# State-space loop: four of 32 first-half units move from VectorE to TensorE, and the skip additions from TensorE to GpSimd

## The chip, the cores and the metric

One Trainium2 chip, one of its cores. The metric is the device time of one execution of the whole program in microseconds (us). Engines: PE is TensorE (matrix multiply), DVE is VectorE, ACT is ScalarE, POOL is GpSimd, SP is SyncE, which issues the DMAs.

## What is computed

Four batches of 512 tokens by 512 channels go through attention, a feed-forward block, latent attention, the feed-forward block again, a state-space layer, a quantised linear layer, grouped attention and the linear layer again, each added to the residual. The change touches the recurrence of the state-space layer only:

```python
dt = jax.nn.softplus(ts @ W_dt.T + b_dt)
A = -jnp.exp(A_log.astype(jnp.float32))
def step(state, inp):
    dt_t, B_t, C_t, u_t = inp
    dA = jnp.exp(dt_t[..., None] * A)
    state = state * dA + (dt_t * u_t)[..., None] * B_t[:, None, :]
    y = jnp.einsum('bdn,bn->bd', state, C_t)
    return (state, y)
y = ys.transpose(1, 0, 2) + x * D
y = y * jax.nn.silu(gate)
```

There are 1024 inner channels (8 blocks of 128) and 16 states n for each. The skip is `x * D`.

## The kernel before, in words

Channels lie on the 128 partitions, time (512) along the free axis. The loop's piece of work is a **unit**: one block j of 128 channels and two states n, so 128x1024 elements. Units are numbered u = 0 to 63 in a batch; four of them, k = u % 4, make a group q = u // 4. Groups 0 to 7 are the first half (states 0 to 7 of blocks 0 to 7), groups 8 to 15 the second (states 8 to 15 of the same blocks). The loop runs once per batch, four times in all. The order on each engine is written out by hand in `scan_tensor`, `scan_scalar`, `scan_gpsimd`, `scan_vector` and `scan_sync`; engines meet by semaphores only, and each works through its own list in order.

For a unit:

- **drive** (POOL, L1528): `xs * B` into one of five slots (slot u % 5, the one named xn for u % 5 = 2, arena for the others). It waits until the unit five before has left its slot: for an even one until PE has turned it, for an odd one until PE has added it up.
- **decays** (ACT, L1484, two instructions of 128x511): `exp(dt * A)` into PSUM banks 0 to 3, two for even and two for odd units. They wait for the scan of unit u-2; where VectorE left its state in those banks (odd units), for the weighting of u-2, and a short L1481 restores a column.
- **scan** (DVE, L1583): the recurrence over time.
- Even units (`on_tensor`): the state stays in its slot. PE **turns** it (`turn`, L1355, 8 transposes into banks 4 and 5), ACT **copies** it out (`copy_turned`, L1466, two of 128x512), and PE **adds** it into bank 6 through diagonal matrices that hold C (`add_turned`, L1365, 8 matmuls of 128x128, 16 in the records).
- Odd units: the state lands in the decay banks, DVE **weights** it with C (L1590, 128x1024), and PE adds it into bank 6 (`add_weighted`, L1375, two matmuls of 128x512 with the identity, four in the records).

A group begins with the skip: PE puts `x * D` (made by ACT before, L1417, held in y) into bank 6 by a matmul with the identity (L1390), after bank 6 has been read out. In the first half the read-out is ACT's `keep` (L1458), a copy of bank 6 into y(j). In ACT's list `keep(q-1)` stands behind the decays of unit 4q+1 and ahead of the decays of unit 4q+2 and the copies of unit 4q. In the second half y(j) goes back into bank 6 in the skip's place, and DVE reads out (`read_out`, L1575). From unit 49 on PE also does half of the output projection between the units (L1313).

The diagonals for k = 0 and k = 2 lie in the memory of `crep` rows 0, 1, 4 and 5; ACT makes those of the first half (L1451, in units 1 and 3), POOL those of the second (L1510, behind the drives of units 34 and 36). SP reloads `brep` and `crep` between the halves. The tile `xT` (4 x 512 a partition) holds the layer's normalised input; its last reader is the gate projection (L1293), before the loop.

Of the kernel before, what the change touches and what calls it, by code (L numbers as in the profile page):

```python
# [28 lines left out]
NT = S // P  # L29
# [23 lines left out]
class Memory:  # L53
# [153 lines left out]
    def state(self, u):  # L207

        return self.unit(u) if on_tensor(u) or on_gpsimd(u) else self.decay(u)
# [11 lines left out]
def on_gpsimd(u):  # L221
    return False


def held_upto(u):

    return sum(1 for x in range(u + 1) if on_gpsimd(x))


def summed_upto(u):  # L230

    return (u + 1) // 2


def swept_upto(u):

    return summed_upto(u) - held_upto(u)


class Signals:  # L240


    def __init__(self, once, each):
# [86 lines left out]
        self.held_weighted = sem("held_weighted")  # L330
# [943 lines left out]
def scan_tensor(pe, m, s):  # L1274
# [73 lines left out]
    def turn(u):  # L1348
        pe.wait_ge(s.scanned, u + 1)
        for x in range(2):  # L1350
            n = u + x
            if n >= 2:
                pe.wait_ge(s.state_copied, n - 1)
            for t in range(NT):
                mm = pe.transpose(m.bank[:, 4 + x, t * P:(t + 1) * P], m.unit(u)[:, x, t * P:(t + 1) * P], m.ident[:, :])  # L1355
            mm.then_inc(s.state_turned, 1)

    def add_turned(u):
        k = u % 4
        pe.wait_ge(s.diagonals, 2 * (u // (4 * NM)) + k // 2 + 1)  # L1360
        for x in range(2):
            n = u + x
            pe.wait_ge(s.state_copied, n + 1)
            for t in range(NT):
                mm = pe.matmul(m.bank[:, 6, t * P:(t + 1) * P], m.turned[n % 4][:, t * P:(t + 1) * P],  # L1365
                               m.diagonals(k)[:, x, t, :], start=False, stop=False)
            mm.then_inc(s.state_added, 1)

    def add_weighted(u):
        if on_gpsimd(u):  # L1370
            pe.wait_ge(s.held_weighted, held_upto(u))
        else:
            pe.wait_ge(s.weighted, swept_upto(u))
# [6 lines left out]
    for q in range(2 * NM):  # L1380
        half, j = divmod(q, NM)
        for k in range(4):
# [28 lines left out]
def scan_scalar(act, m, s):  # L1411
# [43 lines left out]
    def keep(j):  # L1455

        act.wait_ge(s.summed, 2 * (j + 1))
        act.activation(m.y(j), m.bank[:, 6, :], ACT.Copy).then_inc(s.y_kept, 1)  # L1458

    def copy_turned(u):  # L1460
        for x in range(2):
            n = u + x
# [5 lines left out]
    for q in range(2 * NM):  # L1468
        half, j = divmod(q, NM)
        for k in range(4):  # L1470
# [5 lines left out]
            if u >= 2:  # L1476
                if on_tensor(u - 2) or on_gpsimd(u - 2):
# [18 lines left out]
def scan_gpsimd(pool, m, s):  # L1496

    def weight(u):
        k = u % 4
        pool.wait_ge(s.scanned, u + 1)  # L1500
        pool.wait_ge(s.rep_c[k], 16 * (u // (4 * NM) + 1))
        pool.tensor_tensor(m.unit(u), m.unit(u), m.crep[:, 2 * k:2 * k + 2, :],
                           ALU.mult).then_inc(s.held_weighted, 1)

    def diagonal(k):

        n = 8 + 2 * k
        pool.wait_ge(s.state_added, 4 * (NM - 1) + k + 2)
# [3 lines left out]
        one.then_inc(s.diagonals, 1)  # L1512
# [7 lines left out]
    for u in range(units):  # L1520
# [5 lines left out]
        if u >= 5:  # L1526
            pool.wait_ge(*((s.state_turned, u - 5 + 2) if on_tensor(u - 5) else (s.summed, summed_upto(u - 5))))
        pool.tensor_tensor(m.unit(u), m.xs[:, j, :].unsqueeze(1).to_broadcast([P, 2, S]),  # L1528
                           m.brep[:, 2 * k:2 * k + 2, :], ALU.mult).then_inc(s.driven, 1)
        if u in (4 * NM + 2, 4 * NM + 4):  # L1530
            diagonal(u - 4 * NM - 2)
        if u >= 2 and on_gpsimd(u - 2):
            weight(u - 2)


def scan_vector(dve, m, s):
# [36 lines left out]
    def read_out(j):  # L1573
        dve.wait_ge(s.summed, 2 * (NM + j + 1))
        dve.tensor_tensor(m.y(j), m.bank[:, 6, :], m.gate[:, j, :], ALU.mult).then_inc(s.y_made, 1)  # L1575

    for q in range(2 * NM):
        half = q // NM
        for k in range(4):
# [7 lines left out]
            if not on_tensor(u) and not on_gpsimd(u):  # L1587
# [12 lines left out]
def scan_sync(sp, m, s, rows):  # L1600
# [4 lines left out]
    for half in range(2):  # L1605
# [640 lines left out]
```

## Time and profile before

| what | us |
|---|---|
| median of 3 runs | 3616.01 (3610.55 to 3619.65) |
| the profiled execution's own time | 3623.53 |
| its span in the profile | 3621.8 |
| mean granted clock of TensorE | 0.957 of full |
| `keep` (L1458), 32 times: first and last start | 551.0 and 2850.5 |

The page gives each engine's busy time over the whole span. The other views used are: windows (busy time of every engine between two moments, with the granted clock of TensorE), the timeline (instructions in order of time, those of one line merged, with the idle time of the engine ahead of them and what ended it in square brackets) and the groups by line. Starts are counted from the beginning of the span. The first batch's loop runs from 535 to 732 us; in the other three the distances between the `keep`s are the same to 0.02 us.

### The profile page before, as it was taken

How to read it: one execution, taken by the hardware profiler on the slowest of the kernel's cores; microseconds unless marked ns; L12 is line 12 of the kernel's file. 1: busy time of each engine (PE TensorE's matmuls, PEld its weight loads, DVE VectorE, ACT ScalarE, POOL GpSimd, SP SyncE). 2: the span in 40 equal slices, each digit the busy share in tenths (PEclk: the TensorE clock that was granted, in tenths of full speed). 3: DMA queues.
4: the chain of work that ended last, by engine and by line, in shares of the span. 5: the costliest groups of instructions: out<-in, count | busy, mean ns of one | idle time of the engine just before them, and what ended most of it. 6: DMA issues, size and time to landing. Idle time of an engine off the chain costs nothing.

```text
span 3621.8 us, 46051 instructions
## 1 busy us (share of the span) xinstructions
PE 3288.6 (91%) x17140; PEld 1665.7 (46%) x17184; DVE 2322.3 (64%) x3061; ACT 1654.4 (46%) x3015; POOL 1092.1 (30%) x828
## 2 busy tenths in 40 slices
PE   7979899999988989999789899997898898999999
PEld 3432336654423356544233566442244654544554
DVE  4558469956373699573644996646548975474564
ACT  1525457524354476243453763343627633342533
POOL 0079328710200188201000783010006840101010
PEclk9999999998989999989899999999999998998999
DMA  6030010031200010222000112220001113112020
GB/s 195 15 100 1 1 36 36 1 118 49 75 11 1 7 43 22 87 80 75 11 1 1 35 36 81 86 75 11 2 0 36 36 41 90 29 55 82 13 60 13
DMA packets 138676, 158.06 MB, mean 44 GB/s; under 512 B 49885, under 2 KB 99801, under 8 KB 138329
## 3 DMA queue, kind: packets, MB, share of 16 engines
q1 hardware_dynamic: 137977, 154.70, 13.5%
q8 instruction: 143, 2.34, 0.3%
q14 instruction: 76, 0.62, 0.1%
q10 hardware_dynamic: 480, 0.39, 0.0%
HBM read 101.43 MB, written 11.27 MB: 31 GB/s over the span
## 4 chain that ended last, share of the span: by engine, by line
PE 76%; DVE 8%; ACT 7%; issue 5%; DMA 2%; SPq 1%; ACTq 0%; DVEq 0%
PE banks L653 8%; PE banks L636 7%; PE banks L604 6%; PE banks L1365 6%; PE banks L1375 5%; PE banks L1142 4%; DVE row_max L709 3%; PE banks L1293 3%; PE banks L1280 3%; PE banks L824 3%; PE banks L983 3%; PE banks L1195 3%; PE banks L424 3%; ACT arena L772 2%; PE banks L1132 2%
## 5 line engine op out<-in xcount | busy, mean ns | idle before, releaser
L772 ACT ACTIVATE arena<-banks 128x512 f32<-128x512 f32 (+1 forms) x1216 | 652.0, 577 | 598.1 <-PE banks L639 378.5
L709 DVE TENSOR_REDUCE row_max<-banks 128x1 f32<-128x384 f32 (+4 forms) x960 | 739.9, 793 | 255.2 <-PE banks L607 170.4
L403 POOL TENSOR_SCALAR ln_rstd<-ln_mean_var 128x1 f32<-128x1 f32 x112 | 42.3, 378 | 1864.4 <-DVE ln_mean_var L359 1864.4
L604 PE MATMUL banks<-arena 96*128 96x128 bf16 (+2 forms) x1504 | 474.5, 365 | 87.9 <-DVE arena L1039 41.2
L1528 POOL TENSOR_TENSOR arena<-arena 128x1024 f32<-128x1024 f32 x204 | 477.9, 2366 | 132.8 <-PE banks L1375 93.0
L636 PE MATMUL banks<-arena 128*128 128x512 bf16 (+4 forms) x1524 | 450.8, 336 | 58.6 <-ACT arena L772 21.5
L1484 ACT ACTIVATE banks<-arena,A 128x511 f32<-128x511 f32 x512 | 330.5, 679 | 60.2 <-DVE arena L1583 50.4
L653 PE MATMUL banks<-arena 128*32 128x512 f32 (+3 forms) x3072 | 326.5, 498 | 0.9
L604 PEld LDWEIGHTS banks<-arena 96*128 96x128 bf16 (+1 forms) x1536 | 146.7, 103 | 385.6 <-DVE row_max L709 219.1
L434 ACT ACTIVATE xT<-banks 128x512 f32<-128x512 f32 x144 | 84.9, 597 | 477.4 <-PE banks L415 477.4
L1365 PE MATMUL banks<-arena 128*128 128x128 f32 x2048 | 258.3, 279 | 45.2 <-ACT arena L1466 45.2
L1365 PEld LDWEIGHTS banks<-arena 128*128 128x128 f32 x2048 | 242.4, 193 | 112.3 <-issue 111.4
L636 PEld LDWEIGHTS banks<-arena 98*128 98x128 bf16 (+1 forms) x1536 | 149.5, 99 | 270.4 <-ACT arena L772 153.9
L1583 DVE TENSOR_TENSOR_SCAN banks<-banks,arena 128x1024 f32<-128x1024 f32 x104 | 236.7, 2276 | 0.0
L1583 DVE TENSOR_TENSOR_SCAN arena<-banks,arena 128x1024 f32<-128x1024 f32 x100 | 228.0, 2280 | 10.0 <-ACT banks L1484 10.0
L465 DVE TENSOR_TENSOR x_res<-x_res,banks 128x512 f32<-128x512 f32 x128 | 87.6, 684 | 223.1 <-PE banks L983 94.4
L607 PE MATMUL banks<-maskS,identb 128*128 128x128 bf16 x1024 | 221.0, 240 | 0.0
L639 PE MATMUL banks<-maskT,identb 128*128 128x128 bf16 x1024 | 201.3, 223 | 0.0
L1375 PE MATMUL banks<-arena,ident 128*128 128x512 f32 x416 | 196.5, 595 | 2.6 <-DVE arena L1590 2.6
L1181 DVE SCALAR_TENSOR_TENSOR arena<-banks,b,arena 128x512 f32<-128x512 f32 (+1 forms) x88 | 66.0, 750 | 186.8 <-PE banks L1142 186.6
L1142 PE MATMUL banks<-arena,V 128*128 128x512 f32 (+1 forms) x352 | 164.9, 594 | 5.5 <-ACT arena L1162 5.5
L453 POOL TENSOR_TENSOR x_res<-x_res,bias_rows 128x512 f32<-128x512 f32 x96 | 118.6, 1268 | 151.3 <-DMA x_res<-x_mid 137.6
(206 smaller groups left out, 5098.7 us busy)
## 6 DMA issues: line engine op xcount, KB each, us to landing
arena<-arena SPq DMA_DIRECT2D x312, 128.0 KB
arena<-state_rows SPq DMA_DIRECT2D x48, 512.0 KB, 3.8
arena<-in_W_inT SPq DMA_DIRECT2D x8, 2048.0 KB, 10.8
arena<-in_W_outT SPq DMA_DIRECT2D x4, 2048.0 KB, 10.9
arena<-in_x SPq DMA_DIRECT2D x4, 1024.0 KB, 5.9
arena<-in_wq SPq DMA_DIRECT2D x4, 1024.0 KB, 5.4
arena<-in_wk SPq DMA_DIRECT2D x4, 1024.0 KB, 9.2
arena<-in_wv SPq DMA_DIRECT2D x4, 1024.0 KB, 11.2
```

The lines of the kernel that those rows point to most:

```text
L604: mm = pe.matmul(bank[:, at], a.q(GRP * hg + g)[0:a.rows[0]][:, qt * P:(qt + 1) * P], a.k(GRP * hg + g)[0:a.rows[0]][:, 0:tile.width], sta ...
L607: mm = pe.matmul(bank[:, at.stop - P:at.stop], m.identb[:, :], m.maskS[:, :], start=False, stop=True)
L636: mm = pe.matmul(m.bank[:, a.second_bank(i), at], a.k(GRP * hg + g)[0:a.rows[1]][:, kt * P:(kt + 1) * P], a.q(GRP * hg + g)[0:a.rows[1]][: ...
L653: mm = pe.matmul(m.bank[32 * g:32 * g + 32, a.value_bank, lo:S], a.v(GRP * hg + g, kt), a.probs[:, (n2 * hg + x) % SLOTS, tile.columns(g)] ...
L709: dve.tensor_reduce(m.mx[:, hg % 2, v:v + a.pair * tile.heads], scores, AX.X, ALU.max).then_inc(a.maxed, 1)
L772: act.activation(a.probs[:, i % SLOTS, tile.all()], m.bank[:, a.second_bank(i), tile.all()], ACT.Exp, scale=a.scale).then_inc(a.exped, 1)
L1142: pe.matmul(m.bank[0:w, 1 + 2 * z + j % 2, :], m.V1[:, z * INTER + j * P:z * INTER + j * P + w], m.pT, start=True, stop=True).then_inc(f.h ...
L1365: mm = pe.matmul(m.bank[:, 6, t * P:(t + 1) * P], m.turned[n % 4][:, t * P:(t + 1) * P], m.diagonals(k)[:, x, t, :], start=False, stop=False)
L1375: mm = pe.matmul(m.bank[:, 6, :], m.ident[:, :], m.unit(u)[:, x, :], start=False, stop=(u % 4 == 3 and x == 1))
L1484: one = act.activation(m.decay(u)[:, x, 1:S], m.dt[:, j, 1:S], ACT.Exp, scale=m.A[:, j, n:n + 1])
L1528: pool.tensor_tensor(m.unit(u), m.xs[:, j, :].unsqueeze(1).to_broadcast([P, 2, S]), m.brep[:, 2 * k:2 * k + 2, :], ALU.mult).then_inc(s.dr ...
L1583: dve.tensor_tensor_scan(m.state(u).rearrange("p j n -> p (j n)"), m.decay(u).rearrange("p j n -> p (j n)"), m.unit(u).rearrange("p j n -> ...
```

## The change

1. `on_tensor(u)` is also true for u % 8 == 5 in the first half: units 5, 13, 21 and 29 of each batch are turned by PE, copied by ACT and added through diagonals, and their weighting by DVE and the two matmuls of 128x512 go.
2. Their diagonals (k = 1) are made by POOL behind the drive of unit 1, in rows 0 and 1 of xT.
3. In the first half the skip matmul on PE goes. Unit 4q's first matmul starts bank 6 anew instead.
4. `keep(j)` copies bank 6 into row 2 + j % 2 of xT, and POOL adds that to y(j), which holds the skip (`add_skip`, 128x512), behind the drive of unit 4j+10. From j = 2 `keep` waits for the addition two before it.
5. In the second half PE's matmul of y(j) waits for that addition. Counts of the semaphores are worked out by `turned_upto`, `turned_rows` and `swept_upto`. `on_gpsimd`, `held_upto` and POOL's `weight`, which no unit used, go.

```diff
-def on_tensor(u):
-
-    return u % 2 == 0
+def on_tensor(u):
+
+    return u % 2 == 0 or (u < 4 * NM and u % 8 == 5)
+
+
+def turned_upto(u):
+
+    return sum(1 for x in range(u + 1) if on_tensor(x))
+
+
+def turned_rows(u):
+
+    return 2 * (turned_upto(u) - 1)
...
     def diagonals(self, k):
 
+        if k == 1:
+            return self.xT[:, 0:2, :].rearrange("p x (t n) -> p x t n", t=NT)
         return self.crep[:, 2 * k:2 * k + 2, :].rearrange("p x (t n) -> p x t n", t=NT)
...
     def add_turned(u):
         k = u % 4
-        pe.wait_ge(s.diagonals, 2 * (u // (4 * NM)) + k // 2 + 1)
+        if k == 1:
+            pe.wait_ge(s.more_diagonals, 1)
+        else:
+            pe.wait_ge(s.diagonals, 2 * (u // (4 * NM)) + k // 2 + 1)
         for x in range(2):
-            n = u + x
+            n = turned_rows(u) + x
             pe.wait_ge(s.state_copied, n + 1)
             for t in range(NT):
                 mm = pe.matmul(m.bank[:, 6, t * P:(t + 1) * P], m.turned[n % 4][:, t * P:(t + 1) * P],
-                               m.diagonals(k)[:, x, t, :], start=False, stop=False)
+                               m.diagonals(k)[:, x, t, :], start=(u < 4 * NM and k + x + t == 0), stop=False)
             mm.then_inc(s.state_added, 1)
...
             if k == 0:
                 if q >= 1:
                     pe.wait_ge(*((s.y_kept, q) if q - 1 < NM else (s.y_made, q - NM)))
-                pe.wait_ge((s.skipped, s.y_kept)[half], j + 1)
-                pe.matmul(m.bank[:, 6, :], m.ident[:, :], m.y(j), start=True, stop=False)
+                if half:
+                    pe.wait_ge(s.skipped, NM + j + 1)
+                    pe.matmul(m.bank[:, 6, :], m.ident[:, :], m.y(j), start=True, stop=False)
...
     def keep(j):
 
-        act.wait_ge(s.summed, 2 * (j + 1))
-        act.activation(m.y(j), m.bank[:, 6, :], ACT.Copy).then_inc(s.y_kept, 1)
+        act.wait_ge(s.summed, swept_upto(4 * j + 3))
+        if j >= 2:
+            act.wait_ge(s.skipped, NM + j - 1)
+        act.activation(m.xT[:, 2 + j % 2, :], m.bank[:, 6, :], ACT.Copy).then_inc(s.y_kept, 1)
...
+    def add_skip(j):
+        pool.wait_ge(s.y_kept, j + 1)
+        pool.tensor_tensor(m.y(j), m.y(j), m.xT[:, 2 + j % 2, :], ALU.add).then_inc(s.skipped, 1)
...
+        if u == 1:
+            pool.wait_ge(s.c_copied, 1)
+            pool.wait_ge(s.gates, NM)
+            diagonal(1, 2).then_inc(s.more_diagonals, 1)
...
+        if u >= 10 and u % 4 == 2 and u < 4 * NM + 10:
+            add_skip((u - 10) // 4)
```

TensorE's list from the turn of unit 4 (group 1) to the turn of unit 6, before:

```order
L1355 MATMUL banks<-ident,arena 128x128 [waits state_copied,scanned]
L1355 MATMUL banks<-ident,arena 128x128 x3
L1355 MATMUL banks<-ident,arena 128x128 [waits state_copied]
L1355 MATMUL banks<-ident,arena 128x128 x3
L1390 MATMUL banks<-arena,ident 128x512 [waits skipped,y_kept]
L1365 MATMUL banks<-arena 128x128 [waits state_copied,diagonals]
L1365 MATMUL banks<-arena 128x128 x3
L1365 MATMUL banks<-arena 128x128 [waits state_copied]
L1365 MATMUL banks<-arena 128x128 x3
L1375 MATMUL banks<-arena,ident 128x512 [waits weighted]
L1375 MATMUL banks<-arena,ident 128x512
L1355 MATMUL banks<-ident,arena 128x128 [waits state_copied,scanned]
```

and now, from the adds of unit 4 on (L1353 turns, L1366 adds, L1373 adds a weighted unit):

```order
L1366 MATMUL banks<-arena 128x128 [waits state_copied,diagonals,y_kept]
L1366 MATMUL banks<-arena 128x128 x3
L1366 MATMUL banks<-arena 128x128 [waits state_copied]
L1366 MATMUL banks<-arena 128x128 x3
L1353 MATMUL banks<-ident,arena 128x128 [waits state_copied,scanned]
L1353 MATMUL banks<-ident,arena 128x128 x3
L1353 MATMUL banks<-ident,arena 128x128 [waits state_copied]
L1353 MATMUL banks<-ident,arena 128x128 x3
L1366 MATMUL banks<-xT,arena 128x128 [waits state_copied,more_diagonals]
L1366 MATMUL banks<-xT,arena 128x128 x3
L1366 MATMUL banks<-xT,arena 128x128 [waits state_copied]
L1366 MATMUL banks<-xT,arena 128x128 x3
```

The skip's row is gone, and unit 5's two matmuls of 128x512 have become a turn and the adds that wait for ScalarE's copies of it; behind these come the turn and the adds of unit 6 as before.

ScalarE's list from `keep(0)` to `keep(1)`, before (L1458 is `keep`, L1484 decays, L1466 copies of a turned unit):

```order
L1458 ACTIVATE arena<-banks 128x512 [waits summed]
L1484 ACTIVATE banks<-arena,A 128x511 [waits scanned]
L1484 ACTIVATE banks<-arena,A 128x511
L1466 ACTIVATE arena<-banks 128x512 [waits state_added,state_turned] x2
L1481 ACTIVATE banks<-minus_half 128x2 [waits weighted]
L1484 ACTIVATE banks<-arena,A 128x511 x2
L1484 ACTIVATE banks<-arena,A 128x511 [waits scanned,dt_made]
L1484 ACTIVATE banks<-arena,A 128x511
L1466 ACTIVATE arena<-banks 128x512 [waits state_added,state_turned] x2
L1481 ACTIVATE banks<-minus_half 128x2 [waits weighted]
L1484 ACTIVATE banks<-arena,A 128x511 x2
L1458 ACTIVATE arena<-banks 128x512 [waits summed]
```

and now (each line is one further down):

```order
L1459 ACTIVATE xT<-banks 128x512 [waits summed]
L1485 ACTIVATE banks<-arena,A 128x511 [waits scanned]
L1485 ACTIVATE banks<-arena,A 128x511
L1467 ACTIVATE arena<-banks 128x512 [waits state_added,state_turned] x2
L1485 ACTIVATE banks<-arena,A 128x511 [waits scanned]
L1485 ACTIVATE banks<-arena,A 128x511
L1467 ACTIVATE arena<-banks 128x512 [waits state_added,state_turned] x2
L1485 ACTIVATE banks<-arena,A 128x511 [waits scanned,dt_made]
L1485 ACTIVATE banks<-arena,A 128x511
L1467 ACTIVATE arena<-banks 128x512 [waits state_added,state_turned] x2
L1482 ACTIVATE banks<-minus_half 128x2 [waits weighted]
L1485 ACTIVATE banks<-arena,A 128x511 x2
```

The copies of unit 5 are new, behind the decays of unit 7, which wait for unit 5's scan and not for its weighting.

## Rows read from the trace of the kernel before

**Rows 1.** The page, part 1: busy time of each engine, share of the span.
```profile
PE 3288.6 (91%) x17140; PEld 1665.7 (46%) x17184; DVE 2322.3 (64%) x3061; ACT 1654.4 (46%) x3015; POOL 1092.1 (30%) x828
```

**Rows 2.** Windows: stretch, length, busy PE, PEld, DVE, ACT, POOL, clock, DMA share, GB/s.
```profile
562.20:573.40 11.20, 10.19 (x61) 7.12 (x60) 11.13 (x7) 7.86 (x16) 9.41 (x4) 1.00 0.00 0
640.40:652.50 12.10, 10.49 (x59) 6.88 (x57) 11.93 (x7) 6.93 (x15) 11.36 (x5) 1.00 0.00 1
```

**Rows 3.** Timeline of VectorE, units 8, 9, 10 and 12: start, duration, instruction.
```profile
558.55 2.28 DVE L1583 TENSOR_TENSOR_SCAN arena<-banks,arena 128x1024 f32<-128x1024 f32 x1
560.75 2.27 DVE L1583 TENSOR_TENSOR_SCAN banks<-banks,arena 128x1024 f32<-128x1024 f32 x1
...
564.20 2.28 DVE L1583 TENSOR_TENSOR_SCAN arena<-banks,arena 128x1024 f32<-128x1024 f32 x1
...
569.84 2.28 DVE L1583 TENSOR_TENSOR_SCAN xn<-banks,xn 128x1024 f32<-128x1024 f32 x1
```

**Rows 4.** Timeline of TensorE and ScalarE, from `keep(1)` to `keep(2)`.
```profile
561.96 1.04 PE L1355 MATMUL banks<-ident,arena 128*128 128x128 f32 x8
...
562.16 0.60 ACT L1458 ACTIVATE arena<-banks 128x512 f32<-128x512 f32 x1 [2.10 <-PE banks L1375]
...
562.65 1.29 ACT L1484 ACTIVATE banks<-arena,A 128x511 f32<-128x511 f32 x2
...
562.83 1.11 PE L1390 MATMUL banks<-arena,ident 128*128 128x512 f32 x2
...
563.88 1.07 ACT L1466 ACTIVATE arena<-banks 128x512 f32<-128x512 f32 x2
...
564.61 2.02 PE L1365 MATMUL banks<-arena 128*128 128x128 f32 x16 [0.67 <-ACT arena L1466]
...
566.47 1.88 PE L1375 MATMUL banks<-arena,ident 128*128 128x512 f32 x4
...
568.18 1.04 PE L1355 MATMUL banks<-ident,arena 128*128 128x128 f32 x8
...
568.82 1.09 ACT L1466 ACTIVATE arena<-banks 128x512 f32<-128x512 f32 x2 [0.95 <-PE banks L1355]
...
569.56 2.02 PE L1365 MATMUL banks<-arena 128*128 128x128 f32 x16 [0.34 <-ACT arena L1466]
...
571.42 1.88 PE L1375 MATMUL banks<-arena,ident 128*128 128x512 f32 x4
...
573.34 0.60 ACT L1458 ACTIVATE arena<-banks 128x512 f32<-128x512 f32 x1 [1.99 <-PE banks L1375]
```

**Rows 5.** Timeline: the first and the eighth `keep`, and the first read-out.
```profile
550.98 0.60 ACT L1458 ACTIVATE arena<-banks 128x512 f32<-128x512 f32 x1 [2.17 <-PE banks L1375]
...
629.25 0.60 ACT L1458 ACTIVATE arena<-banks 128x512 f32<-128x512 f32 x1 [1.44 <-PE banks L1375]
...
640.43 0.69 DVE L1575 TENSOR_TENSOR arena<-banks,arena 128x512 f32<-128x512 f32 x1 [0.56 <-PE banks L1375]
```

**Rows 6.** Group 0: the windows around the clock's rise, then the timeline.
```profile
540.00:542.00 2.00, 2.00 (x5) 0.92 (x5) 1.97 (x3) 1.97 (x5) 2.00 (x1) 0.51 0.00 0
542.00:544.00 2.00, 2.00 (x18) 1.76 (x16) 2.00 (x2) 2.00 (x6) 2.00 (x2) 1.00 0.00 0
...
539.92 1.92 PE L1390 MATMUL banks<-arena,ident 128*128 128x512 f32 x2
540.50 1.06 ACT L1466 ACTIVATE arena<-banks 128x512 f32<-128x512 f32 x2
...
545.29 1.04 PE L1355 MATMUL banks<-ident,xn 128*128 128x128 f32 x8
546.48 1.05 ACT L1466 ACTIVATE arena<-banks 128x512 f32<-128x512 f32 x2
```

**Rows 7.** GpSimd: an addition of 128x512 (groups by line), the drives of units 14 and 15.
```profile
L453 POOL TENSOR_TENSOR x_res<-x_res,bias_rows 128x512 f32<-128x512 f32 x96 | 118.6, 1268 | 151.3 <-DMA x_res<-x_mid 137.6
...
568.50 4.67 POOL L1528 TENSOR_TENSOR arena<-arena 128x1024 f32<-128x1024 f32 x2 [1.49 <-PE banks L1375]
```

More of the change, by code:

```diff
@@ L207, in state @@
     def state(self, u):
-        return self.unit(u) if on_tensor(u) or on_gpsimd(u) else self.decay(u)
+        return self.unit(u) if on_tensor(u) else self.decay(u)
     def diagonals(self, k):
+        if k == 1:
+            return self.xT[:, 0:2, :].rearrange("p x (t n) -> p x t n", t=NT)
         return self.crep[:, 2 * k:2 * k + 2, :].rearrange("p x (t n) -> p x t n", t=NT)
 def on_tensor(u):
-    return u % 2 == 0
[L221 to L232, printed above, removed]
+    return u % 2 == 0 or (u < 4 * NM and u % 8 == 5)
[3 more added lines that the diff above has]
+    return 2 * (turned_upto(u) - 1)
 def swept_upto(u):
-    return summed_upto(u) - held_upto(u)
+    return u + 1 - turned_upto(u)
 class Signals:
@@ L1476, in scan_scalar @@
             if u >= 2:
[L1477 removed]
+                if on_tensor(u - 2):
                     act.wait_ge(s.scanned, u - 1)
@@ L1496, in scan_gpsimd, with diagonal @@
 def scan_gpsimd(pool, m, s):
[L1498 to L1508, printed above, removed]
+    def diagonal(k, n):
         for x in range(2):
@@ L1511, in diagonal @@
                                      m.cT[:, :, n + x:n + x + 1].to_broadcast([P, NT, P]), ALU.mult)
-        one.then_inc(s.diagonals, 1)
+        return one
+    def add_skip(j):
+        pool.wait_ge(s.y_kept, j + 1)
+        pool.tensor_tensor(m.y(j), m.y(j), m.xT[:, 2 + j % 2, :], ALU.add).then_inc(s.skipped, 1)
     for j in range(NM):
@@ L1526, in scan_gpsimd @@
         if u >= 5:
-            pool.wait_ge(*((s.state_turned, u - 5 + 2) if on_tensor(u - 5) else (s.summed, summed_upto(u - 5))))
+            pool.wait_ge(*((s.state_turned, turned_rows(u - 5) + 2) if on_tensor(u - 5) else (s.summed, swept_upto(u - 5))))
         pool.tensor_tensor(m.unit(u), m.xs[:, j, :].unsqueeze(1).to_broadcast([P, 2, S]),
                            m.brep[:, 2 * k:2 * k + 2, :], ALU.mult).then_inc(s.driven, 1)
+        if u == 1:
+            pool.wait_ge(s.c_copied, 1)
+            pool.wait_ge(s.gates, NM)
+            diagonal(1, 2).then_inc(s.more_diagonals, 1)
         if u in (4 * NM + 2, 4 * NM + 4):
-            diagonal(u - 4 * NM - 2)
-        if u >= 2 and on_gpsimd(u - 2):
-            weight(u - 2)
+            again = u - 4 * NM - 2
+            pool.wait_ge(s.state_added, turned_rows(4 * (NM - 1) + again) + 2)
+            diagonal(again, 8 + 2 * again).then_inc(s.diagonals, 1)
+        if u >= 10 and u % 4 == 2 and u < 4 * NM + 10:
+            add_skip((u - 10) // 4)
 def scan_vector(dve, m, s):
@@ L1586, in scan_vector @@
                                    ALU.add).then_inc(s.scanned, 1)
-            if not on_tensor(u) and not on_gpsimd(u):
+            if not on_tensor(u):
                 dve.wait_ge(s.scanned, u + 1)
```

14 lines of the change are left out of this document (5 added, 9 removed).

## The prediction

> **What bounds the kernel now.** I read first the page: TensorE is busy for 91% of the span, VectorE for 64% [rows 1]. That is an average over stages, and the change touches one only: the first half of the state-space loop, 32 units in 8 groups of four (q = 0 to 7), run once in each of the 4 batches. So I read that stage by windows of one group: in 11.2 us VectorE is busy for 11.13, TensorE for 10.19, ScalarE for 7.86, GpSimd for 9.41 [rows 2]. VectorE looks like the bound, and a VectorE saving like a gain. VectorE's own timeline says what a unit costs it: a unit turned by TensorE holds it from 558.55 to 560.75, 2.20 us, and a unit that it weights itself from 560.75 to 564.20, 3.45 us. A group takes two of each, so the start moves from 558.55 to 569.84, 11.29 us [rows 3].
>
> But there is a second clock here. ScalarE's copy of the finished sum (`keep`, L1458) starts at 562.16 and again at 573.34 [rows 4]: 11.18 us, not 11.29. From the first `keep` at 550.98 to the eighth at 629.25 there are 7 steps of 11.18, and ScalarE's wait for TensorE before it shrinks from 2.17 to 1.44 [rows 5]. A follower of VectorE would have VectorE's period. So TensorE and ScalarE walk a chain of their own, which starts late and gains 0.11 us a group on VectorE. Its steps, start to start [rows 4]:
> - `keep` 562.16, then the decays of unit 10 at 562.65 (0.49), then the copies of turned unit 8 at 563.88 (1.23), then TensorE adds them through the diagonals from 564.61 (0.73);
> - the weighted unit 9 from 566.47 (1.86), the turn of unit 10 from 568.18 (1.71), its copies from 568.82 (0.64), its adds from 569.56 (0.74), the weighted unit 11 from 571.42 (1.86), and the next `keep` at 573.34 (1.92).
> The sum is 11.18. VectorE is tied to it: decays of unit 10 stand behind `keep` on ScalarE, run from 562.65 for 1.29 us, and the scan of unit 10 starts at 564.20 [rows 3, 4], a quarter of a microsecond after them. The two clocks are level, and whichever gets longer sets the time.
>
> **The change, part by part.** *Unit 4q+1 of every second group (q = 1, 3, 5, 7) goes from VectorE to TensorE:* 4 a batch, 16 in all. VectorE gets shorter by 3.45 - 2.20 = 1.25 us for each, and every two groups want 22.58 - 1.25 = 21.33 us of it. The chain gets longer. It loses the weighted add of that unit (1.71) and gains turn to copy (0.64), copy to add (0.74) and the adds (1.86) = 3.24: **+1.53 us**. Nothing overlaps these, since the order shows the turn of unit 4q+1 behind the adds of unit 4q, and the turn of 4q+2 behind the adds of 4q+1: TensorE stands between each turn and its adds, as it does now for 0.34 us in front of unit 10's [rows 4].
> Is something else later than this chain? Walk an odd group from its `keep` at 0: decays of 4q+2 0.49, copies of 4q 1.72 to 2.79, adds of 4q from 2.45; ScalarE does the decays of 4q+3 from 2.79 to about 4.05, the turn of 4q+1 starts at 4.31, its copies at 4.95 (ScalarE is free 0.9 us before), its adds at 5.69, the turn of 4q+2 at 7.55, copies 8.19, adds 8.93, the weighted unit at 10.79, `keep` at 12.71 = 11.18 + 1.53. The scan of 4q+2 can run from about 1.9 to 4.1 and that of 4q+3 to 6.5 with its weighting to 7.6, before 10.79 wants it. So two groups take 11.18 + 12.71 = 23.89 us where VectorE now takes 22.58 and would need 21.33. VectorE idles for some 2.5 us in each two groups, behind decays that are late because `keep` is.
> Bounds of the 1.53: below, if copies hid entirely, turn and adds cost TensorE 0.87 (561.96 to 562.83) + 1.86 against 1.71, +1.02 [rows 4]; above, if the copies had to wait for another pair of decays, 1.23 more, +2.76. I take 1.53, since every hand-over in it has a row of the same kind, and ScalarE has 0.9 us to spare there.
>
> *Eight skip matmuls of a batch leave TensorE.* Each costs it 0.9 to 1.1 us, but stands between a turn and adds that wait for ScalarE: after the one at 562.83 TensorE is idle for another 0.67 us [rows 4]. Worth 0 on the chain. In group 0 it costs more: it starts at 539.92 at the low clock and lasts 1.92 us, and without it unit 0's adds could begin at 541.24 (copies at 540.50, plus 0.74). The chain meets ScalarE again at the copies of unit 2, 546.48, which follow its decays and not TensorE, so 0 again [rows 6].
> What the clock does there is less sure. The granted clock is 0.51 (1.2 GHz) in 540 to 542 and 1.00 (2.4 GHz) from 542 on, after eight transposes and the skip [rows 6]; without the skip there are transposes, a pause, then the adds. If the clock stayed low through unit 0's adds and unit 1's, these would take twice 1.86 and 1.71: 541.24 + 3.72 + 3.42 = 548.4, and copies of unit 2 at about 549.5, 3.0 us late; 12 us over four batches. If it rises with the same amount of work as now, some 1 us is lost, and TensorE has nearly that to spare (545.29 for the turn of unit 2 plus 0.64 is 0.55 before 546.48, and the adds begin some 0.4 earlier). I take 0 and keep +12 for the range.
> The Trainium skill (TensorE: Matmul & The Clock Gate, Part 4: PE-mode transpose) says that transposes do not count as activity for the clock in the way that matmuls do; by that rule the removed skip was the only counted work ahead of unit 0's adds, and the dearer figure would be the sum's. The rows here cannot tell the two apart, as the skip ended with the rise.
>
> *GpSimd adds the skips* (128x512, 1.27 us as L453's adds of that shape) *and makes the diagonals in xT* (two operations of that shape a batch, 2.5 us at that price). A drive takes 2.34 us (two in 4.67), and GpSimd waits 1.49 us for TensorE before the drive of unit 14 at 568.50 [rows 7]: in each group 9.41 + 1.27 = 10.7 us of work for 11.2 to 12.7, so the adds fall into waits. The drive of unit 14 ends at 570.84, and its scan comes two slots (5.65 us) behind that of unit 12 at 569.84 [rows 3], at about 575.5: a lead of over 4 us. 0. The diagonals stand before the drive of unit 2 and may delay the first scans by some tenths, which ScalarE's decays of unit 4, behind diagonals of its own, hide. 0. SyncE's reloads wait for the same units or earlier ones: 0.
>
> *After the first half* nothing gives the delay back: `keep` at 629.25 to the first read-out at 640.43 is 11.18 again, with VectorE waiting [rows 5]; all later stages follow it.
>
> **The sum.** 16 x 1.53 = +24.5 us on the profiled execution's 3623.5, 3648.0. That execution lies 7.5 above the median of the runs, 3616.0; against the median it is **3640.5**, +0.7%.
>
> **The rivals.**
> 1. *VectorE sets the pace, and the change is faster.* It is busy for 99% of the stage [rows 2]. If `keep` and the copies only follow it, and TensorE catches up when it gets earlier, each two groups take 21.33 us for 22.58: 16 x 1.25 = 20 us, **3596**. It decides if the chain of two groups can go below 21.33; between that and 22.58 part of the gain remains. Against it is that the chain is 22.36 now, with a period of its own, and that even the bound of +1.02 lengthens it. 0.08.
> 2. *In between:* something in an odd group shortens (ScalarE waits less at `keep`, as no weighting of unit 4q+1 delays its decays) and gives most back; within 10 us, **3616 to 3626**. No row shows such a wait. 0.06.
> 3. *The clock rises later in group 0*, as above: 24.5 + 12, **3652**. 0.06.
> 4. *GpSimd becomes the bound:* if its waits for slots stay and each of the 32 adds comes on top, 32 x 1.27 = 41 us, **3657**. It decides where a drive ends after the decays of its unit; the lead is over 4 us. Or TensorE's clock falls, since it is busy less: 2 x 10.19 - 2 x 1.0 - 1.71 + 0.87 + 1.86 = 19.4 us of 23.9, 81% for 91%; it is 1.00 at 10.49 of 12.1 us (87%) too [rows 2], and a fall would cost far more than all else. 0.04.
> 5. *The forecast:* 0.76.
>
> **How the numbers follow.** The bounds +1.02 and +2.76 give +16 and +44 us: 3632 and 3660; the likelier part of the upper side is the clock's 3652. With some 4 us for the spread of the runs shown the range is 3628 to 3654. About 0.3% (11 us) is what a measurement here can tell from no change. Faster by more: 0.08; within: 0.06; slower: 0.86.
>
> **What the changed profile would show.** Intervals between `keep`s alternate 11.2 and 12.7 us (rival 1: all near 10.7; GpSimd bound: drives that end as scans start). VectorE idle for some 2.5 us of two groups, released by ScalarE's decays. TensorE's idle time before odd-unit adds about 0.3 us, released by the copies. The eighth `keep` comes about 84.4 us after the first instead of 78.3 (seven steps, four of them odd). GpSimd's waits shorter by the adds. I am wrong if odd intervals are 11.5 or less, or if the time moves elsewhere than in these four intervals of each batch.

## The result, and the profile after

The changed kernel takes **3655.77 us** (median of 4 runs, 3650.91 to 3659.09) against 3615.48 us (3610.55 to 3619.65) of the kernel before, run beside it: a ratio of 1.0109, interval 1.0097 to 1.0121, or +40.3 us (35 to 44 by the interval). The forecast was slower, 3640.5, with a range up to 3654.0. The sign holds; the time is 1.8 us past the range, and the cost is 40 us where the sum said 24.5.

The profiled execution took 3659.09 us (span 3657.3, mean granted clock 0.956). Its page, part 1, answers to [rows 1]:

```profile
PE 3291.6 (90%) x17440; PEld 1689.4 (46%) x17440; DVE 2310.3 (63%) x3045; ACT 1666.7 (46%) x3031; POOL 1137.6 (31%) x868
```

VectorE lost 12.0 us of work and GpSimd gained 45.5; TensorE's total hardly moved. These sums say nothing of the 40 us. The `keep`s do. ScalarE's timeline, first batch, the first four and the eighth (start, duration, instruction, and in brackets the idle time ahead and what ended it):

```profile
552.60 0.60 ACT L1459 ACTIVATE xT<-banks 128x512 f32<-128x512 f32 x1 [2.15 <-PE banks L1373]
...
565.30 0.60 ACT L1459 ACTIVATE xT<-banks 128x512 f32<-128x512 f32 x1 [2.16 <-PE banks L1373]
...
576.48 0.60 ACT L1459 ACTIVATE xT<-banks 128x512 f32<-128x512 f32 x1 [2.10 <-PE banks L1373]
...
589.18 0.60 ACT L1459 ACTIVATE xT<-banks 128x512 f32<-128x512 f32 x1 [2.15 <-PE banks L1373]
...
636.94 0.60 ACT L1459 ACTIVATE xT<-banks 128x512 f32<-128x512 f32 x1 [2.15 <-PE banks L1373]
```

The steps alternate, 12.70 (group 1), 11.18 (group 2), 12.70, and so on in all four batches, where [rows 4, 5] had 11.18 throughout. The eighth comes 84.34 us after the first. But the first stands at 552.60 and not at 550.98, although the loop begins at the same moment (the memset of a batch's loop at 533.29 against 533.24 before). Windows over group 1 and group 2 (length, busy PE, PEld, DVE, ACT, POOL, clock, DMA share, GB/s) answer to [rows 2]:

```profile
552.60:565.30 12.70, 10.41 (x78) 8.77 (x77) 10.21 (x6) 8.62 (x17) 11.39 (x6) 1.00 0.01 1
565.30:576.50 11.20, 9.25 (x59) 6.82 (x58) 10.74 (x7) 7.81 (x16) 9.56 (x5) 1.00 0.00 0
```

No engine is busy throughout: VectorE is idle for 2.95 us of the two groups, TensorE is busy for 19.66 of 23.90 (82%), at full clock. This is a chain of hand-overs, not an engine at its limit. TensorE, ScalarE and VectorE in group 1, where unit 5 is the new one:

```profile
554.41 2.29 DVE L1583 TENSOR_TENSOR_SCAN arena<-banks,arena 128x1024 f32<-128x1024 f32 x1 [1.65 <-ACT banks L1485]
...
555.04 2.02 PE L1366 MATMUL banks<-arena 128*128 128x128 f32 x16 [1.61 <-ACT arena L1467]
...
556.90 1.04 PE L1353 MATMUL banks<-ident,arena 128*128 128x128 f32 x8
...
557.54 1.08 ACT L1467 ACTIVATE arena<-banks 128x512 f32<-128x512 f32 x2 [0.96 <-PE banks L1353]
...
558.28 2.02 PE L1366 MATMUL banks<-xT,arena 128*128 128x128 f32 x16 [0.34 <-ACT arena L1467]
...
560.14 1.04 PE L1353 MATMUL banks<-ident,arena 128*128 128x128 f32 x8
```

From the turn of unit 5 at 556.90 to the turn of unit 6 at 560.14 are 3.24 us: 0.64 to the copies, 0.74 to the adds, 1.86 of adds. The adds of unit 4 now wait 1.61 us for ScalarE, in place of the skip and 0.67 [rows 4], and end when they did.

**Where the 40 us are.** I measured each batch's loop from its memset to its last read-out, and the attention passes from the end of one residual addition to the next.

| part | before | after | difference |
|---|---|---|---|
| 16 odd steps between `keep`s | 11.18 | 12.70 | +24.3 |
| memset to first `keep`, four batches | 4 x 17.74 | 19.31, 18.64, 19.23, 18.80 | +5.0 |
| four loops in all | 790.21 | 819.48 | +29.3 |
| grouped attention, passes 2 and 3 | 123.82, 123.92 | 128.10, 127.12 | +7.5 |

That is 36.8 of the 40.3; the rest is within the ratio's interval. (The two profiled executions themselves are 35.6 us apart. The stages outside the loops scatter: the stretch from one batch's last read-out to the next batch's memset took 540 to 549 us in these two profiles, and its three differences cancel to 0.2 us.) The 7.5 us lie in a stage that the change doesn't touch, more than 200 us behind the last loop. TensorE's timeline there, passes 2 and 3:

```profile
3189.28 1.89 PE L896 MATMUL banks<-xT,arena 128*128 128x256 f32 x8
3194.52 2.98 PE L896 MATMUL banks<-xT,arena 128*128 128x256 f32 x8 [3.35 <-issue]
...
3346.91 1.89 PE L896 MATMUL banks<-xT,arena 128*128 128x256 f32 x8
3352.52 3.59 PE L896 MATMUL banks<-xT,arena 128*128 128x256 f32 x8 [3.71 <-issue]
```

and the same place before, where the line is L898:

```profile
3161.12 1.89 PE L898 MATMUL banks<-xT,arena 128*128 128x256 f32 x8
3163.24 1.99 PE L898 MATMUL banks<-xT,arena 128*128 128x256 f32 x8 [0.22 <-issue]
```

The first eight matmuls are the last thing in the body of TensorE's loop over batches (`ahead_of_queries_tensor`), the second eight the first thing in it (`queries_tensor`): the idle 3.35 and 3.71 us lie at the jump back, waiting for nothing that the profile shows ("issue"). The matmuls behind each of them are slow as well (2.98 and 3.59 us for 1.99).

### The profile page after: what moved, and what is told of

Read it like the earlier page. It is cut to its first block, busy times and chain, and to the rows that moved or that the text cites. A ratio compares the mean times of both kernels' runs of the same rounds, so it can differ in the third digit from the quotient of the medians.

```text
span 3657.3 us, 46687 instructions
## 1 busy us (share of the span) xinstructions
PE 3291.6 (90%) x17440; PEld 1689.4 (46%) x17440; DVE 2310.3 (63%) x3045; ACT 1666.7 (46%) x3031; POOL 1137.6 (31%) x868
## 4 chain that ended last, share of the span: by engine, by line
PE 77%; ACT 7%; DVE 7%; issue 5%; DMA 2%; SPq 1%; ACTq 0%; DVEq 0%
PE banks L651 8%; PE banks L1366 7%; PE banks L634 6%; PE banks L602 6%; PE banks L1373 5%; PE banks L1140 4%; PE banks L1291 3%; PE banks L1278 3%; PE banks L822 3%; PE banks L981 3%; PE banks L1193 3%; DVE row_max L707 3%; PE banks L422 3%; ACT arena L770 2%; PE banks L1130 2%
## 5 line engine op out<-in xcount | busy, mean ns | idle before, releaser
L602 PE MATMUL banks<-arena 128*128 128x512 bf16 (+4 forms) x1536 | 482.6, 366 | 80.2 <-DVE arena L1037 39.7
L634 PE MATMUL banks<-arena 128*128 128x512 bf16 (+4 forms) x1536 | 452.8, 335 | 53.1 <-DMA arena<-max_rows 19.1
L1366 PE MATMUL banks<-arena 128*128 128x128 f32 x2048 | 264.0, 283 | 74.6 <-ACT arena L1467 74.6
L1366 PEld LDWEIGHTS banks<-arena 128*128 128x128 f32 x2048 | 246.7, 196 | 122.3 <-issue 122.3
L1583 DVE TENSOR_TENSOR_SCAN arena<-banks,arena 128x1024 f32<-128x1024 f32 x116 | 263.8, 2281 | 31.2 <-ACT banks L1485 31.2
L1583 DVE TENSOR_TENSOR_SCAN banks<-banks,arena 128x1024 f32<-128x1024 f32 x88 | 201.2, 2286 | 9.9 <-ACT banks L1485 9.8
L1467 ACT ACTIVATE arena<-banks 128x512 f32<-128x512 f32 x288 | 155.0, 589 | 65.5 <-PE banks L1353 64.3
L1373 PE MATMUL banks<-arena,ident 128*128 128x512 f32 x352 | 168.7, 602 | 2.5 <-DVE arena L1590 2.5
```

Source lines behind the costliest of these rows:

```text
L602: mm = pe.matmul(bank[:, at], a.q(GRP * hg + g)[0:a.rows[0]][:, qt * P:(qt + 1) * P], a.k(GRP * hg + g)[0:a.rows[0]][:, 0:tile.width], sta ...
L634: mm = pe.matmul(m.bank[:, a.second_bank(i), at], a.k(GRP * hg + g)[0:a.rows[1]][:, kt * P:(kt + 1) * P], a.q(GRP * hg + g)[0:a.rows[1]][: ...
L1373: mm = pe.matmul(m.bank[:, 6, :], m.ident[:, :], m.unit(u)[:, x, :], start=False, stop=(u % 4 == 3 and x == 1))
L1583: dve.tensor_tensor_scan(m.state(u).rearrange("p j n -> p (j n)"), m.decay(u).rearrange("p j n -> p (j n)"), m.unit(u).rearrange("p j n -> ...
```

## Experiments

The theory after the result: the odd steps are the chain of the prediction (24), the start of each loop is the clock (5), and the two stalls come from where TensorE's code now lies (7.5). Rivals to each are in the texts. "Loops" are the four loops in all, 790.21 before and 819.48 after.

### The change in its two halves

`e2_units_only`: the units go to TensorE, the skips stay there (before's skips; the diagonals in xT are made as in the change):

```diff
-    return u % 2 == 0
+    return u % 2 == 0 or (u < 4 * NM and u % 8 == 5)
```

> The kernel before with one part of the change: four units of 32 are turned by TensorE (diagonals in xT), but the skips stay matmuls on TensorE and keep writes y. Theory 'chain': intervals between keeps alternate 11.18 and 12.71 us, the first keep is 17.7 us behind the memset, each batch's loop is 6.1 us longer than before, and the time is 3615.5 + 24.5 = 3640; if the 11 us that the changed kernel lost outside the loops come with this part, 3651. Rival 'clock': the loss of the changed kernel comes from the low clock at the start of the loop, and this kernel is within 10 us of before.

`e3_skips_only`: the changed kernel without the units (and without GpSimd's first diagonals):

```diff
-    return u % 2 == 0 or (u < 4 * NM and u % 8 == 5)
+    return u % 2 == 0
```

> The kernel before with the other part: GpSimd adds the skips, no skip matmul on TensorE in the first half, even units alone are turned. Theory 'chain and clock': all keeps 11.18 us apart, the first one 0.9 to 1.6 us late, each loop 1 to 1.6 us longer, 3620 in all; 3631 if the 11 us lost outside the loops come with this part. Rival 'GpSimd': the additions stand on the path, intervals are 11.5 us or more, and the time is over 3631 with the loss inside the loops.

Measured: e2 3638.34 us, ratio 1.0059 (1.0045 to 1.0073), loops +24.7; e3 3626.74 us, 1.0029 (1.0016 to 1.0042), loops +2.2. The first `keep`s of e2, and then of e3 (ScalarE's timeline, first batch):

```profile
548.12 0.60 ACT L1456 ACTIVATE arena<-banks 128x512 f32<-128x512 f32 x1 [1.77 <-PE banks L1373]
...
560.82 0.60 ACT L1456 ACTIVATE arena<-banks 128x512 f32<-128x512 f32 x1 [2.15 <-PE banks L1373]
```

```profile
550.46 0.60 ACT L1459 ACTIVATE xT<-banks 128x512 f32<-128x512 f32 x1 [2.15 <-PE banks L1373]
...
561.64 0.60 ACT L1459 ACTIVATE xT<-banks 128x512 f32<-128x512 f32 x1 [2.09 <-PE banks L1373]
```

The 12.70 comes with the units alone, skip on TensorE or not; the skips' removal gives the chain nothing (11.18 stays 11.18) and costs at the start: the first `keep` comes 17.73 us after the memset in e2's first batch, as before (18.25 in one of the other three), but 18.06 to 18.66 in e3. That e2 starts in time although it makes the diagonals in xT, and e3 late although it doesn't, also clears those diagonals of the late start. And e3 has the two stalls (3.8 and 3.4 us), while e2 has none, so the stalls belong neither to the units nor to the chain.

### Is it the chain, and what frees it

`e8_all_groups` moves unit 4q+1 of all eight groups, 16 more in all:

```diff
-    return u % 2 == 0 or (u < 4 * NM and u % 8 == 5)
+    return u % 2 == 0 or (u < 4 * NM and u % 4 == 1)
```

> The changed kernel with unit 4q+1 turned by TensorE in every group of the first half, eight a batch in place of four. Theory 'chain': every interval between keeps is 12.7 us, 16 more units at 1.52 us, 24 us more than the changed kernel: 3680, give or take the stalls outside (8 us). Rival 'VectorE': VectorE saves another 1.25 us a unit, 3635.

Measured 3676.57 us, 1.0165 (1.0149 to 1.0182), loops 849.00. Every step is 12.70:

```profile
553.90 0.60 ACT L1459 ACTIVATE xT<-banks 128x512 f32<-128x512 f32 x1 [2.16 <-PE banks L1373]
...
566.60 0.60 ACT L1459 ACTIVATE xT<-banks 128x512 f32<-128x512 f32 x1 [2.15 <-PE banks L1373]
...
579.30 0.60 ACT L1459 ACTIVATE xT<-banks 128x512 f32<-128x512 f32 x1 [2.15 <-PE banks L1373]
```

A unit costs 1.52 us in an even group as in an odd one; in group 0, at the low clock, 2.1 to 3.3 us by batch (first `keep`s 21.41 to 21.98 after the memset, where the changed kernel has 18.64 to 19.31).

`e4_two_banks` cuts the chain: sums go into banks 6 and 7 in turn in the first half, so TensorE no longer waits for the `keep` just before, and `keep` moves one unit down in ScalarE's list, behind the copies of unit 4q. `e7_before_two_banks` is the same edit on the kernel before.

```diff
+def sum_bank(q):
+
+    return 6 + (q % 2 if q < NM else 0)
...
-                if q >= 1:
-                    pe.wait_ge(*((s.y_kept, q) if q - 1 < NM else (s.y_made, q - NM)))
+                if 2 <= q <= NM:
+                    pe.wait_ge(s.y_kept, q - 1)
+                if q > NM:
+                    pe.wait_ge(s.y_made, q - NM)
...
-            if k == 1 and 1 <= q <= NM:
+            if k == 2 and 1 <= q <= NM:
```

> The changed kernel with the link through keep cut: in the first half groups sum into PSUM banks 6 and 7 in turn, and keep(q-1) stands behind the copies of unit 4q on ScalarE, not ahead of them. Theory 'chain': the 23.9 us of two groups hang on keep, decays, copies; with that link gone two groups take what TensorE's hand-overs (5 x 3.24 + 3 x 1.71 = 21.3) and VectorE (21.3) need, 21.3 to 22.3 us, against 22.6 before the change and 23.9 in the changed kernel, so 20 to 40 us less than the changed kernel: 3615 to 3635 with the losses outside the loops, below 3615 without them. Rival 'hand-overs alone': keep is no part of it, the odd groups stay 12.7 us and the even ones 11.2, time 3655.

> The kernel before with two sum banks in the first half and keep(q-1) behind the copies of unit 4q; no unit moved, skips still on TensorE. Theory 'two clocks, level': with the chain cut VectorE's 11.29 us a group remain, keeps 11.29 us apart, loops 788 to 791 us in all (before 790.2), time 3617. Rival 'chain only': groups fall to TensorE's 10.4 us, loops 28 us shorter.

Measured: e4 3614.48 us, 0.9991 (0.9979 to 1.0003), loops 781.40; e7 3612.46 us, 0.9988 (0.9976 to 1.0000), loops 787.87. Windows of e4 over an odd and an even group, and of e7 over one group:

```profile
571.33:582.75 11.42, 10.40 (x78) 8.77 (x78) 11.23 (x7) 8.64 (x17) 11.42 (x7) 1.00 0.01 2
582.75:592.86 10.11, 9.24 (x58) 6.82 (x58) 10.07 (x7) 7.87 (x17) 10.11 (x6) 1.00 0.00 0
```

```profile
573.00:584.30 11.30, 10.39 (x61) 6.92 (x60) 11.23 (x7) 7.88 (x15) 9.43 (x5) 1.00 0.01 1
```

Both clocks of the prediction show. Before, with the chain cut, the step is VectorE's 11.29, busy for 11.23 of 11.30: VectorE and chain were level, and cutting the chain alone buys 2.3 us of loops. After, with the chain cut, two groups take 21.53 us for 23.88, near VectorE's 21.33; VectorE is busy for 21.30 of the 21.53. GpSimd, with the skip additions on it, is busy for all 21.53 by its rows, but its drives still end some 3 us ahead of the scans that need them (the drive of unit 17 at 576.21, its scan at 579.23), so no row shows VectorE waiting for it. The edit is two at once, the bank and the place of `keep`.

Would the place of `keep` alone have done it? `e9_keep_later` and `e10_keep_later_before` move `keep` only (the last two lines of the diff above) in the changed kernel and in the one before:

> The changed kernel with one line moved: keep(q-1) stands on ScalarE behind the copies of unit 4q (k == 2 for k == 1), one sum bank as before. Theory 'chain': of the link keep, decays, copies, adds (2.45 us from keep to the adds) there remains keep to adds, some 0.8 us; the chain of two groups falls from 23.9 to 20.5 us, under VectorE's 21.3, and the time is that of the kernel with two banks: keeps 10.1 and 11.4 us apart, 3610 to 3618 with the stalls at the second loop's back edge, some 40 us under the changed kernel. Rival 'bank': TensorE has to wait for the bank's copy in any order, and only a second bank frees it; intervals stay over 11.1 and 12.5 us.

> The kernel before with the same one line moved. Theory 'two clocks, level': VectorE alone needs 11.29 us a group, so breaking the chain gives nothing: keeps 11.29 us apart in the long run, the loops within 2 us of before (790.2 us in all), time 3617. Rival 'chain only': the time falls by 1 us a group or more, 32 us.

Measured: e9 3640.56 us, 1.0066 (1.0052 to 1.0080), loops 809.05, steps 12.34 and 10.83; e10 3635.52 us, 1.0049 (1.0035 to 1.0063), loops 806.40, step 11.69. Both expectations missed: e9 is over 22 us above its upper bound, and e10 loses 16 us in its loops where nothing was expected. Timeline of e9, ScalarE and TensorE from the turn of unit 4q to its adds:

```profile
583.45 1.04 PE L1353 MATMUL banks<-ident,arena 128*128 128x128 f32 x8
...
584.09 1.08 ACT L1467 ACTIVATE arena<-banks 128x512 f32<-128x512 f32 x2 [1.37 <-PE banks L1353]
...
585.06 0.60 ACT L1459 ACTIVATE xT<-banks 128x512 f32<-128x512 f32 x1
...
585.72 2.05 PE L1366 MATMUL banks<-arena 128*128 128x128 f32 x16 [1.23 <-ACT xT L1459]
```

I had counted the decays (1.23 us) as leaving the chain. But the copies themselves wait for a turn that follows the finished sum, so turn, copies and `keep` still stand in a row: 2.27 us from turn to adds in place of 2.65 [rows 4], 0.38 less; the steps are 0.35 to 0.36 shorter. In e10 one more thing gets into the row, the skip matmul:

```profile
585.93 0.60 ACT L1458 ACTIVATE arena<-banks 128x512 f32<-128x512 f32 x1
...
586.59 1.13 PE L1390 MATMUL banks<-arena,ident 128*128 128x512 f32 x2 [1.23 <-ACT arena L1458]
...
587.55 1.95 PE L1365 MATMUL banks<-arena 128*128 128x128 f32 x16
```

It waits for `keep` and keeps the adds waiting 0.96 us. So the skip matmul is free only while it lies in the gap that the copies leave, as it did before; taking it off TensorE is worth something beside an edit that closes that gap (e9's even steps, without it, are 0.86 shorter than e10's). The second bank with `keep` in its old place was not run.

### The start of each loop

`e1b_warm`: the changed kernel, with one matmul put back in group 0 only, where before's skip stood. Its result is overwritten by the adds of unit 0, and it does nothing for the output.

```diff
                     pe.wait_ge(s.skipped, NM + j + 1)
                     pe.matmul(m.bank[:, 6, :], m.ident[:, :], m.y(j), start=True, stop=False)
+                elif q == 0:
+                    pe.wait_ge(s.skipped, 1)
+                    pe.matmul(m.bank[:, 6, :], m.ident[:, :], m.y(0), start=True, stop=True)
```

> The changed kernel with one matmul added: group 0's skip matmul on TensorE is back (its result is overwritten by unit 0's adds). Theory 'clock': the first keep of each batch comes 17.7 us behind the memset that opens the loop (changed kernel: 18.6 to 19.3), intervals stay 11.2 and 12.7 us, each loop is 0.9 to 1.6 us shorter, 4 to 6 us in all. Rival 'diagonals': GpSimd's diagonals in xT, ahead of the drive of unit 2, make the first keep late; then it stays at 18.6 to 19.3 us. The two stalls of 3.7 us at the back edge of the second loop over batches may come or go with the moved code; they are read apart.

Measured 3640.46 us, 1.0066 (1.0054 to 1.0079), loops 815.49: 4.0 less than after. The first `keep`s come 18.23, 17.74, 18.24 and 17.73 us after their memsets, against 17.74 before and 18.64 to 19.31 after. What the clock does, windows of the changed kernel in the first batch (compare [rows 6], where it is 1.00 from 542 on):

```profile
542.00:544.00 2.00, 2.00 (x12) 2.00 (x11) 2.00 (x1) 2.00 (x6) 2.00 (x1) 0.50 0.00 0
544.00:546.00 2.00, 2.00 (x7) 1.48 (x7) 1.97 (x2) 2.00 (x7) 2.00 (x2) 0.50 0.00 0
546.00:548.00 2.00, 2.00 (x9) 0.96 (x9) 1.97 (x3) 0.59 (x1) 2.00 (x2) 0.84 0.00 0
```

and its timeline, from the adds of unit 0 to the copies of unit 2:

```profile
541.28 3.76 PE L1366 MATMUL banks<-arena 128*128 128x128 f32 x16 [1.10 <-ACT arena L1467]
544.83 2.78 PE L1373 MATMUL banks<-arena,ident 128*128 128x512 f32 x4
...
547.44 1.04 PE L1353 MATMUL banks<-ident,xn 128*128 128x128 f32 x8
548.08 1.09 ACT L1467 ACTIVATE arena<-banks 128x512 f32<-128x512 f32 x2 [1.49 <-PE banks L1353]
```

By the windows the clock rises at about 546.6, 4.7 us later than before. The adds of unit 0 take 3.55 us, all at 1.2 GHz, the weighted unit 1 takes 2.61, part of it at 1.2 GHz, and the copies of unit 2 start 1.60 us later than in [rows 6]. One matmul of 128x512 with the identity in the place of the skip brings back 4.0 of the 5.0 us. That shows the missing matmul as the cause of most of it; why it counts as it does is not shown. Nor is its price fixed. Over the four batches the first `keep`s come 2.0 us later than before's in e3, 3.4 in e5 (below) and 5.0 in the change, all without that matmul; with it they come 0 (e12, below), 0.5 (e2) and 1.0 us later (e1b). What sets the moment of the rise within these ranges is open.

### The stalls at the jump back

If they hang on where the code lies, matmuls in the setup, which run once at the beginning and whose result nobody reads, must make them go and come. `e5_pad` puts 24 into the changed kernel, `e12_before_padded` 96 (the same lines with 96 for 24) into the one before:

```diff
+    for c in range(24):
+        pe.matmul(m.bank[:, 2, 0:P], m.ident[:, :], m.ident[:, :], start=True, stop=True)
```

> The changed kernel with 24 more matmuls of 128x128 in TensorE's setup, where it waits for loads, so that all code behind lies where it lies in the kernel with the units moved alone. Theory 'place of the code': the two stalls of 3.7 us with nothing to wait for, at the start of grouped attention in the second and third pass of the second loop over batches, go; loops as in the changed kernel (819.5 us), the time falls by 7 to 10 us to about 3647. Rival 'chance': stalls stay, or go with no change of the time outside the loops; 3655.

> The kernel before with 96 matmuls of 128x128 more in TensorE's setup, as many instructions as the change adds ahead of the second loop over batches; they lengthen the setup by 10 us or so and do nothing else. Theory 'place of the code': the two stalls of 3.4 to 3.8 us with nothing to wait for appear at the back edge of the second loop (L898), and its second and third pass of attention take 127 to 128 us for 124. Rival: the stalls belong to the change in some other way; none here.

Measured: e5 3642.80 us, 1.0071 (1.0058 to 1.0084), passes 2 and 3 at 123.90 and 122.65 us, loops 817.88. e12 (one run) 3612.45 us, loops 790.14, the first memset at 533.34 as before, pass 2 at 123.94 for 123.82, pass 3 at 127.36 for 123.92. The waits of TensorE at this place by cause (total us, times, longest), first of after, then of e5, then of e12:

```profile
PE banks L896 <- issue: 7.1, 2, 3.7
```

```profile
PE banks L896 <- issue: 0.4, 2, 0.2
```

```profile
PE banks L898 <- issue: 6.1, 3, 3.7
```

Matmuls more than 3100 us earlier (e5's run at 2.8 to 9.7 us) took the stalls out of the changed kernel and put them into the kernel before, one of 3.7 us and one of 2.1 where e12's text expected two of 3.4 to 3.8. e5 is 13 us faster than after, of which 8.7 lie in passes 2 and 3 and 1.6 in the loops; the rest is within the two intervals. In e12 and e1b a stall of some 2 us in pass 2 cost nothing that can be told (123.94 and 124.01 us), one of 3.7 or 3.8 in pass 3 cost 3.4 to 3.6. Over all runs, passes 2 and 3 took 121.3 to 123.9 us without a stall, 123.7 to 124.0 with one of about 2 us, and 127.0 to 128.3 with one of 3.3 us or more. What takes up the shorter ones was not read. e12's whole time, a single run, shows no cost against a median of 3615.1; what it shows is the pass.

### A version that beats both

`e6_best`: e4 with the matmul of e1b and 21 setup matmuls. `e11_keep_later_best` is the same without the second bank (e9 with both), to price the bank.

> The kernel with two sum banks and the later keep, group 0's matmul and 21 matmuls in the setup (24 in all). If the parts add up: two groups in 21.5 us, loops of 780 us in all or a little less, no stalls at the second loop's back edge, so the kernel with two banks (3614.5) less 8 to 11 us: 3604 to 3607, 0.3% under the kernel before (3617). Rival: the time outside the loops is chance, 3614.

> The changed kernel with keep later, group 0's matmul back and 21 matmuls in the setup. If all three causes found (the chain, the clock at the start, the stalls of 3.7 us by the place of the code) are the whole loss, it is as fast as the kernel with two banks and the same two additions, 3603, 0.4% under the kernel before; if the second bank matters it is slower than that by 5 us or more.

Measured: **e6 3602.75 us, 0.9953 (0.9939 to 0.9967)**, loops 778.31, steps 11.43 and 10.10, no stall over 0.2 us. It is 14 us faster than the kernel before and 53 faster than the change. e11 took 3632.00, 1.0046 (1.0032 to 1.0059), loops 806.66. The second bank is worth 29 us here, and without it the change stays slower than before with all else that was found mended. Against e7, the kernel before with the same bank and the same place of `keep`, e6's loops are 9.6 us shorter: about that much is what the change gives once the chain is cut.

## Why the prediction was right or wrong

- **The two clocks, level before:** right. With the chain cut, the kernel before runs at 11.29 a group (e7), the figure read from [rows 3].
- **"+1.53 us" a moved unit, "16 x 1.53 = +24.5":** right. 1.52 measured, in after, e2 and e8; 24.3 in all. The hand-overs 0.64 and 0.74 and the adds' 1.86 came out to the hundredth, since each had a row of its kind.
- **VectorE's gain is lost:** right. VectorE worked 12.0 us less in all and idled 2.95 us in two groups (2.5 said), behind the decays. Rival 1's mechanism is real, though: with a second bank the two groups take 21.53, near its 21.33. It needed an edit that the change doesn't have.
- **Skips worth 0 on the chain:** right in the groups 1 to 7 (e3).
- **"I take 0 and keep +12" for the clock in group 0:** wrong, and the first of the two steps that failed. The clock did stay low through unit 0's adds, as in rival 3, but rose during unit 1's (the first batch); 5.0 us in all four batches. The working held the rival's mechanism at its full price and the forecast at none, where the 1 us or so that it gave for a later rise was already more than TensorE's slack of 0.55. The rule drawn from the Trainium skill (TensorE: Matmul & The Clock Gate, Part 4: PE-mode transpose), that transposes don't count as activity in the way that matmuls do, pointed the right way: with the transposes but without the skip the clock stayed at 1.2 GHz until adds had run. The dearer figure, 3.0 us a batch at unit 2's copies, was not reached; 1.60 measured. (Its 549.5 is half a microsecond more than 548.4 and the 0.64 from turn to copies make.) No run set transposes against matmuls of the same length, so the rule itself stays open.
- **GpSimd 0:** right. Its additions took what a 128x512 addition takes elsewhere (below), and its drives came in time but for one a batch: behind the diagonals the scan of unit 2 waited 0.3 to 0.4 us for its drive, as it does in e1b, whose second and fourth batch start in time all the same. But GpSimd came close: with the chain cut it is busy all the time.
- **"After the first half" nothing:** the second step that failed. Within the loop it is right (the first read-out follows the eighth `keep` by 11.19 us: 636.94, 648.13), outside it the change cost 7.5 us at the jump back of another loop. No row of before showed such a stall but for the 0.22 above, which no row of the prediction held. The sum took in what the instructions do, and had no term for code that moves.
- **The range** ended at 3654 because the clock's +12 was taken as the whole upper side. With 5.0 and 7.5 the sum would have been 3653.0, 2.8 us under the time measured.

## What to carry to other kernels

Before a work item is moved off an engine that is 99% busy, look for a second clock: write out the chain from one hand-over to the same hand-over a period later, and if its sum equals the period, moving work onto it costs its full length, while moving work off the busy engine gives nothing until the chain is cut (here by a second bank). When an edit changes how many instructions an engine has, compare the idle time with cause "issue" at the jumps back of all its loops, and try a few idle instructions ahead before blaming the edit. A matmul in a gap is free while the gap is there, and may be what brings the clock up early at the start of a stage.

## What the runs showed of the hardware

**A jump back of TensorE's loop cost 3.4 to 3.8 us, about 2, or 0.2, and the number of matmuls ahead of the loop went with it.** The count below is of TensorE's matmul records in the setup and in the three written-out copies of the first loop's pass, against before (worked out from the pages' counts and the edits). The body of this loop is the same in all of them.

| records ahead, against before | kernels | idle at the jumps back into passes 2 and 3, us |
|---|---|---|
| 0 | before, e7, e10 | 0.2 and none, three times |
| +240 | e2, e5, e6, e11 | 0.2 and 0.2, four times |
| +192 | after, e4, e9, e12 | 3.35, 3.71; 3.44, 3.66; 3.39, 1.94; 2.09, 3.68 |
| -48, +198, +432 | e3, e1b, e8 | 3.81, 3.44; 2.04, 3.80; 3.65, 1.86 |

Kernels with the same count agree on whether there are stalls, eleven in three groups; on how long each is they don't, since e9 has the same instructions on TensorE as the changed kernel and a second stall of 1.94 for 3.71. Only the passes entered by a jump had one over 0.6 us; the fourth, which follows in line, had none. The changed kernel's profile has one more, of 2.64 us, at the jump back of the first loop over batches (1537.8 us), which no other run has; its cost can't be told in a stretch that scatters by more. The Trainium skill (Runtime: NRT & Kernel Launch, Instruction fetch mechanics) says that a taken branch whose target is outside the pages that the sequencer holds has to fetch it before it goes on. The place of the stalls agrees; but the body of this loop is the same size whether they come (3.7) or not (0.2), so that rule alone doesn't say when. That the wait is a fetch was not shown, since the profile has no record of it. After a stall of 3.35 us or more the granted clock is lower: 0.64 and 0.54 over the eight matmuls behind the changed kernel's two, which took 2.98 and 3.59 us for 1.99 at 1.00, and that is part of the cost.

**GpSimd's additions did not slow beside VectorE's scans and weightings.** All 32 of the changed kernel, in the view of one line's instructions (min, median, max ns; first and last start):

```profile
L1506 POOL TENSOR_TENSOR arena<-arena,xT x32: 1256/1275/1313, 560.4 to 2889.8; 128x512 f32<-128x512 f32 x32
```

The median of 1275 ns is near the 1268 of L453's additions [rows 7], with VectorE busy for 10.2 of 12.7 us beside them. VectorE's scans and weightings there each read one operand from PSUM (banks); work of another kind beside GpSimd was not tried.
